# Fourteen and then sixteen matrix products that nobody reads, and two turns that wait for a smaller thing, in a decoder layer on eight cores

## The chip, the cores and the metric

The kernel runs on all 8 cores of one Trainium2 chip, one sequence of 512 tokens per core, with no exchange between the cores. The metric is the device time of the slowest core in microseconds (us). Cores 0 to 3 sit on one die, 4 to 7 on the other.

## The reference

Per core, x is 512 x 256 and the context 512 x 256, all in float32:

```python
x = layernorm(x + linear_attention(x))      # 16 heads of 64, elu+1 features, sigmoid gate, causal
x = layernorm(x + cross_attention(x, ctx))  # 16 heads of 16, softmax over 512 keys
x = layernorm(x + real(ifft(fft(x) @ (w_real + i*w_imag))) + bias)
```

The cross attention is softmax(q k^T / 4) v per head, with biases on q, k, v and the output. The last layer is folded into one real 256 x 256 matrix, the mix matrix, which the kernel builds itself from the weights and a table of waves.

## The kernel before

**Stages.** First come the weights and the linear attention, in eight units (two halves of 256 tokens by four quads of four heads). Then comes the cross attention: a loop of 32 steps, one for each of 8 groups (half of the tokens, four heads) and each of 4 tiles of 128 keys. A short tail projects, adds the residual, normalises and applies the mix matrix. The change touches the loop of steps and the tail.

**One step n of the loop on TensorE (PE).** Every engine has its own list in a written order, and waits on semaphores. PE's list is, in the order of the code:
- `scores_by_key(n)` (the products of line 732): scores of 128 keys against 256 queries for four heads, 50 rows of the array for each head, into two of the three banks PJ0, PJ1 and T0. ScalarE (ACT) takes the exponential of both banks (line 1037), which frees them.
- `scores_by_query(k)` for some steps (line 603): the same scores turned round, into S0 and S1 or T1. VectorE (DVE) takes the row maxima of them (line 1250). These maxima are subtracted in a later group, and are sent there as rows by small DMAs after `max_rows` (PE line 611, ACT line 951, DVE line 1256).
- `weigh(n - 1)` (line 746): the weights of the step before times the values, summed in bank OA, which uses columns 0 to 255 of its 512. It waits for the second exponential of step n - 1 and, at the first tile of a group, for ACT to have copied the last group's sums out of OA (`keep_sums`, line 1016).
- `turn_back` (line 756) at some steps: transposes of a group's sums into bank OB. DVE divides by the sum of weights (`normalise`, lines 1265 and 1267) and so frees OB and completes a part of `att_out`.

OB is also the bank of `max_rows`. So a semaphore count of OB stands for any of its uses, in order, and `evacuated_last(OB)` waits for the last one issued, whichever that is.

**The second half of the first layer.** It ends inside the loop. `out_project(7)` at step 2 (line 536) fills T1, DVE computes its norm in a chain of small operations (lines 1192 to 1210), ACT applies it (line 936), PE turns the result at step 4 (`turn_x1`, line 552), and at step 5 `project_queries` (line 575) makes the second half's queries. ACT writes these (line 923), SyncE (SP) and GpSimd (POOL) copy them into their places by DMA, and PE first reads them in `scores_by_query(16)` behind step 9's keys. DVE's list has the norm at step 2, ahead of the maxima of `scores_by_query(10)`, the product of step 3.

**The last steps.** At step 24 PE issues `max_rows(7)` into OB and then, behind `evacuated_last(OB)`, turns the first half of `att_out` (line 779, banks S1 and T1). Step 26 adds the residual (line 766) and projects (line 408 into ps_S). Steps 29 and 30 turn the next tiles. The residual of the other half, the bias (line 761) and the mix follow the loop.

The products of line 408 are float32r, of 128 rows by 128 columns with 256 moving columns. They have the shape and the type of the products that the change adds.

Of the kernel before, what the change touches and what calls it, by code (L numbers as in the profile page):

```python
# [11 lines left out]
P = 128  # L12
# [7 lines left out]
def decoder_kernel(nc, x, x_turned, ctx_turned, w_kv, w_vg, w_qk, w_out, w_qo, qk_bias, b_v, b_o, w_fold, f_bias,  # L20
# [10 lines left out]
    HALF = T // 2  # L31
    NG = 8
# [4 lines left out]
    with ExitStack() as stack:  # L37
        def sb(name, shape, dt=F32):
            return stack.enter_context(nc.sbuf_tensor(name, shape, dt))

        def sem(name):
            return stack.enter_context(nc.semaphore(name))
# [3 lines left out]
        wvg_hi, wvg_lo = (sb(n, [P, QUADS, NC, 512], F32R) for n in ("wvg_hi", "wvg_lo"))  # L46
# [32 lines left out]
        def ks_of(j, r, ts):  # L79
            n = 0 if j < 2 else 1 if j < 4 else 2  # L80
            return ks_parts[n][r, j - KEYS_FROM[n], ts]
# [49 lines left out]
        T0, T1, PJ0, PJ1, S0, S1, OA, OB = BANKS = ["T0", "T1", "PJ0", "PJ1", "S0", "S1", "OA", "OB"]  # L131
        ps = {b: stack.enter_context(nc.psum_tensor("ps_" + b, [P, 512], F32)) for b in BANKS}
# [4 lines left out]
        evacuated = {b: sem("evacuated_" + b) for b in BANKS}  # L137
# [109 lines left out]
        TURN_GATED, PROJECT_GATED, TURN_X1, PROJECT_QUERIES = 0, 2, 4, 5  # L247
        SPECTRUM_AT, MIX_AT = 7, 11
        TURN_ATT, PROJECT_ATT, TURN_X2, TURN_FIRST = 24, 26, 30, 29
        KEY_RING = [PJ0, PJ1, T0]  # L250
        QUERY_RING = [S0, S1, T1]
        TURN_BANKS = [S1, T1]
# [12 lines left out]
        def rows_of(m, n):  # L265
            return slice(m * ROWS, m * ROWS + n)
# [127 lines left out]
        def _(pe):  # L394
            uses = dict.fromkeys(BANKS, 0)

            def claim(bank):
                if uses[bank]:
                    pe.wait_ge(evacuated[bank], uses[bank])
                uses[bank] += 1  # L400

            def evacuated_last(*banks):
                for bank in banks:
                    pe.wait_ge(evacuated[bank], uses[bank])

            def three(out, lhs, rhs, start, stop):
                for n, (i, j) in enumerate(((0, 0), (0, 1), (1, 0))):
# [183 lines left out]
            def scores_by_query(k):  # L591
                u, j, t = row_unit(k)
                if k % (2 * PER_SIDE) == 0:
                    for m in range(SIDES):
                        if u == 0:
                            pe.wait_ge(keys_stacked[m], KEYS_IN_PLACE)
                        pe.wait_ge(queries_stacked[u][m], QUERIES_IN_PLACE)
                row_use[k] = []
                for m, bank in enumerate(row_banks(k)):
                    claim(bank)  # L600
                    row_use[k].append((bank, uses[bank]))
                    r = rows_of(m, STACK)
                    pe.matmul(ps[bank][:], qs[u][r, j, (t % 2) * P:(t % 2 + 1) * P], ks_of(j, r, slice(0, T)),  # L603
                              start=True, stop=True).then_inc(full_dve[bank], 1)

            def max_rows(grp, bank):
                for bank_used, use in row_use[4 * grp + 3]:
                    pe.wait_ge(evacuated[bank_used], use)
                claim(bank)
                for i in range(2):  # L610
                    last = pe.transpose(ps[bank][0:4, i * P:(i + 1) * P], rowmax[:, grp, i, :], ident)
                last.then_inc(full_act[bank], 1)
# [89 lines left out]
            def spectrum():  # L702
                claim(OB)
                for b in range(NC):
                    for a in range(NC):
                        last = pe.matmul(ps[OB][:, b * C:(b + 1) * C], folds[:, a, b * P:(b + 1) * P], waves[:, a, :],
                                         start=(a == b == 0), stop=(a == 1), skip_group_check=True)
                last.then_inc(full_act[OB], 1)

            def mix_matrix():  # L710
                claim(OB)
                for d in range(NC):
                    if d == 1:
                        scores_by_query(ROW_BESIDE_MIX)
                    for b in range(NC):
                        last = pe.matmul(ps[OB][:, d * C:(d + 1) * C], specT[:, b, d * P:(d + 1) * P], waves[:, b, :],
                                         start=(b == d == 0), stop=(b == 1), skip_group_check=True)
                last.then_inc(full_act[OB], 1)

            probs_use, sums_use = {}, {}  # L720

            def scores_by_key(n):
                grp, kt = STEPS[n]
                u, g = divmod(grp, 4)
                banks = [KEY_RING[(2 * n + m) % 3] for m in range(SIDES)]
                for bank in banks:
                    claim(bank)
                probs_use[n] = banks[1], uses[banks[1]]
                for jj in range(2):
                    for m, bank in enumerate(banks):  # L730
                        r = rows_of(m, STACK + 2)
                        last = pe.matmul(ps[bank][:, jj * HALF:(jj + 1) * HALF],  # L732
                                         ks_of(2 * g + jj, r, slice(kt * P, (kt + 1) * P)), qs[u][r, 2 * g + jj, :], start=True, stop=True, skip_group_check=True)
                        if jj == 1:
                            last.then_inc(full_act[bank], 1)

            def weigh(n):
                grp, kt = STEPS[n]
                pe.wait_ge(evacuated[probs_use[n][0]], probs_use[n][1])
                if kt == 0:  # L740
                    claim(OA)
                    sums_use[grp] = uses[OA]
                for jj in range(2):
                    for m in range(SIDES):
                        j = 2 * jj + m
                        last = pe.matmul(ps[OA][32 * j:32 * j + 32, 0:HALF], v2[:, kt, 4 * (grp % 4) + j, :],  # L746
                                         probs[:, n % 2, 2 * m + jj, :], start=(kt == 0), stop=(kt == NT - 1),
                                         skip_group_check=True)
                if kt == NT - 1:
                    last.then_inc(full_act[OA], 1)  # L750

            def turn_back(grp):
                pe.wait_ge(evacuated[OA], sums_use[grp])
                claim(OB)
                for i in range(2):
                    last = pe.transpose(ps[OB][:, i * P:(i + 1) * P], oT[:, grp % 2, i * P:(i + 1) * P], ident)  # L756
                last.then_inc(full_dve[OB], 1)
# [52 lines left out]
            for n, (grp, kt) in enumerate(STEPS):  # L810
                if kt == 0:
                    for m in range(SIDES):
                        pe.wait_ge(mrow_landed[m][grp % 2], 32 * (grp // 2 + 1))
                scores_by_key(n)
                if n in ROWS_AT:
                    scores_by_query(ROWS_AT[n])
                if n > 0:
                    weigh(n - 1)
                if n == SPECTRUM_AT:
                    spectrum()  # L820
                if n in TURN_STEPS:
                    turn_back(TURN_STEPS[n])
                if n in MAXIMA_AT:
                    max_rows(MAXIMA_AT[n], OB)
                if n == MIX_AT:
                    mix_matrix()
                if n == TURN_GATED:
                    turn_gated(LAST, OB)
                if n == PROJECT_GATED:
                    out_project(LAST)  # L830
                if n == TURN_X1:
                    turn_x1(1, T1)
                if n == PROJECT_QUERIES:
                    project_queries(1, T1)
                if n == TURN_ATT:
                    evacuated_last(OB)
                    for c in range(NC):
                        turn_tile(att_out, 0, c)
                if n == PROJECT_ATT:
                    begin_attention(0)  # L840
                    for c in range(NC):
                        project_turned(0, c)
                if n == TURN_X2:
                    pe.wait_ge(x2_ready, 1)
                    for c in range(NC):
                        turn_tile(acc, 0, c)
                if n == TURN_FIRST:
                    evacuated_last(OB)
                    turn_tile(att_out, 1, 0)
            begin_attention(1)  # L850
            project_turned(1, 0)
# [2 lines left out]
            add_bias(OUT_SUMS[0], fb_row[:])  # L854
            turn_back(NG - 1)
            add_residual(OUT_SUMS[0], 0, False)
            evacuated_last(OB)
            turn_tile(att_out, 1, 1)
            claim_sums(OUT_SUMS[1])
            add_bias(OUT_SUMS[1], fb_row[:])  # L860
# [11 lines left out]
        def _(act):  # L872
# [160 lines left out]
            for n, (grp, kt) in enumerate(STEPS):  # L1033
                for m in range(SIDES):
                    bank = KEY_RING[(2 * n + m) % 3]
                    full(bank)
# [419 lines left out]
```

## Time and profile before

| | |
|---|---|
| median of 3 runs | 216.83 us (215.83 to 217.28) |
| the profiled execution's own time | 216.65 us |
| its span on the slowest core (core 6), first to last instruction | 214.9 us |
| what lies outside the span | 1.75 us |
| spans of the eight cores | 211.2 to 214.9 us |
| PE, VectorE, ScalarE busy | 88%, 66%, 49% of the span |

A span is one core's time from its first to its last instruction. The granted clock is the share of full speed that TensorE's clock was given. It has two levels in every row, 1.00 (2.4 GHz) and 0.50 (1.2 GHz). A value between them is a mean over a stretch in which it changed. Times in the trace are counted from the start of the core's own span, and a start in one row less a start in another is a distance in the same core.

### The profile page before, as it was taken

How to read it: one execution, taken by the hardware profiler on the slowest of the kernel's cores; microseconds unless marked ns; L12 is line 12 of the kernel's file. 1: busy time of each engine (PE TensorE's matmuls, PEld its weight loads, DVE VectorE, ACT ScalarE, POOL GpSimd, SP SyncE). 2: the span in 40 equal slices, each digit the busy share in tenths (PEclk: the TensorE clock that was granted, in tenths of full speed). 3: DMA queues.
4: the chain of work that ended last, by engine and by line, in shares of the span. 5: the costliest groups of instructions: out<-in, count | busy, mean ns of one | idle time of the engine just before them, and what ended most of it. 6: DMA issues, size and time to landing. Idle time of an engine off the chain costs nothing.

```text
span 214.9 us, 3909 instructions; the slowest of 8 cores (211.2 to 214.9 us)
## 1 busy us (share of the span) xinstructions
PE 189.4 (88%) x1488; PEld 141.3 (66%) x1488; DVE 141.9 (66%) x340; ACT 104.4 (49%) x211; POOL 22.0 (10%) x40
## 2 busy tenths in 40 slices
PE   0499999999999999999998988698898997989960
PEld 0497998998878989888767945355453443556750
DVE  1258698968398588644956888657377996263383
ACT  3287556636345432542322063535647876568132
POOL 8400000000000000050000101015104111000000
PEclk9999999999999999999999999669999999699999
DMA  5999976369600000072000000006300000000002
GB/s 80 305 174 207 296 232 127 90 84 267 236 0 3 0 0 3 0 119 32 0 0 3 2 0 5 0 2 106 45 0 2 6 2 1 6 0 3 0 0 98
DMA packets 7102, 13.63 MB, mean 63 GB/s; under 512 B 1644, under 2 KB 2732, under 8 KB 7084
## 3 DMA queue, kind: packets, MB, share of 16 engines
q1 hardware_dynamic: 6012, 12.29, 22.2%
q0 software_dynamic: 928, 1.08, 4.4%
q8 instruction: 12, 0.20, 0.5%
q14 instruction: 6, 0.05, 0.1%
q10 hardware_dynamic: 144, 0.00, 0.0%
HBM read 9.57 MB, written 0.52 MB: 47 GB/s over the span
## 4 chain that ended last, share of the span: by engine, by line
PE 69%; DVE 12%; ACT 7%; DMA 6%; issue 3%; SPq 1%; ACTq 0%; DVEq 0%
PE ps_PJ L408 18%; PE ps_T L408 8%; PE ps_OA L746 6%; PE ps_S L603 4%; PE ps_OA L508 3%; DMA wqk_lo<-raw 3%; PE ps_S L461 3%; PE ps_PJ L732 3%; PE ps_OB L508 3%; DMA raw<-in_w_qk 3%; DVE rowmax L1250 3%; PE ps_OB L505 2%; ACT arena L1037 2%; PE ps_T L732 1%; PE ps_OB L756 1%
## 5 line engine op out<-in xcount | busy, mean ns | idle before, releaser
L1250 DVE TENSOR_REDUCE rowmax<-ps_S 128x1 f32<-128x512 f32 x53 | 34.5, 685 | 6.1 <-PE ps_S L603 5.3
L1037 ACT ACTIVATE arena<-ps_PJ 128x512 f32<-128x512 f32 x43 | 24.4, 593 | 17.2 <-PE ps_PJ L732 16.9
L408 PE MATMUL ps_PJ<-ta_hi,wqk_hi 128*128 128x256 f32 x64 | 20.4, 319 | 8.9 <-DVE wqk_lo L1102 8.5
L746 PE MATMUL ps_OA<-arena,v 128*32 128x256 f32 x256 | 21.8, 414 | 0.3 <-ACT arena L1016 0.3
L408 PEld LDWEIGHTS ps_PJ<-ta_hi,wqk_hi 128*128 128x128 f32 x64 | 13.1, 205 | 9.9 <-DVE wqk_lo L1102 8.7
L408 PE MATMUL ps_PJ<-ta_lo,wqk_hi 128*128 128x256 f32 x64 | 18.8, 294 | 0.0
L408 PE MATMUL ps_PJ<-ta_hi,wqk_lo 128*128 128x256 f32 x64 | 18.8, 294 | 0.0
L896 ACT ACTIVATE arena<-ps_PJ 128x512 f32<-128x512 f32 x16 | 9.6, 597 | 15.1 <-PE ps_PJ L408 15.0
L901 ACT ACTIVATE v<-ps_PJ 128x256 f32<-128x256 f32 x14 | 5.4, 385 | 20.7 <-PE ps_PJ L408 20.7
L1108 DVE SCALAR_TENSOR_TENSOR arena<-arena 128x512 f32<-128x512 f32 x16 | 11.1, 691 | 6.2 <-ACT arena L897 6.1
L1037 ACT ACTIVATE arena<-ps_T 128x512 f32<-128x512 f32 x21 | 12.5, 594 | 2.9 <-PE ps_T L732 2.8
L408 PEld LDWEIGHTS ps_PJ<-ta_lo,wqk_hi 128*128 128x128 f32 x64 | 13.2, 206 | 0.0
L408 PEld LDWEIGHTS ps_PJ<-ta_hi,wqk_lo 128*128 128x128 f32 x64 | 13.1, 204 | 0.0
L908 ACT ACTIVATE arena<-ps_T 128x512 f32<-128x512 f32 (+1 forms) x8 | 3.9, 492 | 16.6 <-PE ps_T L473 16.6
L408 PE MATMUL ps_PJ<-wvg_hi,ta_hi 128*128 128x512 f32 x28 | 11.7, 418 | 0.0
L408 PE MATMUL ps_PJ<-wvg_lo,ta_hi 128*128 128x512 f32 x28 | 11.1, 396 | 0.0
L408 PE MATMUL ps_PJ<-wvg_hi,ta_lo 128*128 128x512 f32 x28 | 11.0, 394 | 0.0
L1136 DVE TENSOR_TENSOR arena<-ps_S,ident_mask 128x512 f32<-128x512 f32 x16 | 10.3, 683 | 0.0
L285 POOL DMA_DIRECT2D wqk_hi<-raw x3 | 1.6, 545 | 84.4 <-ACT raw L923 84.4
L746 PEld LDWEIGHTS ps_OA<-arena,v 128*32 128x32 f32 x256 | 5.2, 110 | 7.6 <-issue 5.8
L897 ACT ACTIVATE arena<-ps_PJ 128x512 f32<-128x512 f32 x16 | 9.5, 593 | 0.0
L461 PE MATMUL ps_S<-arena 64*128 64x128 f32 x128 | 9.3, 285 | 0.0
(266 smaller groups left out, 479.8 us busy)
## 6 DMA issues: line engine op xcount, KB each, us to landing
raw<-in_w_vg SPq DMA_DIRECT2D x4, 512.0 KB, 14.4
raw<-in_w_qk SPq DMA_DIRECT2D x3, 512.0 KB, 15.9
raw<-in_w_out SPq DMA_DIRECT2D x4, 256.0 KB, 12.0
raw<-in_w_fold SPq DMA_DIRECT2D x2, 512.0 KB, 10.1
raw<-in_x_turned SPq DMA_DIRECT2D x2, 256.0 KB, 4.8
raw<-in_w_qk SPq DMA_DIRECT2D x2, 256.0 KB, 6.0
raw<-in_ctx_turned SPq DMA_DIRECT2D x1, 512.0 KB, 9.6
raw<-in_w_kv SPq DMA_DIRECT2D x2, 256.0 KB, 12.9
```

What stands on the lines that cost most here:

```text
L408: last = pe.matmul(out, lhs[i], rhs[j], start=start and n == 0, stop=stop and n == 2, skip_group_check=True)
L461: last = pe.matmul(ps[SB[h]][:, ch], k1[hd, i % 2, ch], q1[hd, i % 2, ch], start=True, stop=True)
L508: last = pe.matmul(o[:, h * V1:(h + 1) * V1], sT[:, h, ch], v1[:, i % 2, e, 2 * j + h, :], start=False, stop=True, skip_group_check=True)
L603: pe.matmul(ps[bank][:], qs[u][r, j, (t % 2) * P:(t % 2 + 1) * P], ks_of(j, r, slice(0, T)), start=True, stop=True).then_inc(full_dve[bank ...
L732: last = pe.matmul(ps[bank][:, jj * HALF:(jj + 1) * HALF], ks_of(2 * g + jj, r, slice(kt * P, (kt + 1) * P)), qs[u][r, 2 * g + jj, :], sta ...
L746: last = pe.matmul(ps[OA][32 * j:32 * j + 32, 0:HALF], v2[:, kt, 4 * (grp % 4) + j, :], probs[:, n % 2, 2 * m + jj, :], start=(kt == 0), s ...
L896: act.activation(e_part[:, side, :], ps[PJ[side]][:], ACT.Exp)
L897: act.activation(r_part[:, side, :], ps[PJ[side]][:], ACT.Relu).then_inc(elu_halves, 1)
L1037: act.activation(probs[:, n % 2, 2 * m:2 * m + 2, :], ps[bank][:].rearrange("p (h t) -> p h t", h=2), ACT.Exp, scale=QUERY_SCALE).then_inc ...
L1108: dve.scalar_tensor_tensor((q1, k1)[side][:, i % 2, :], e_part[:, side, :], 1.0, r_part[:, side, :], ALU.min, ALU.add).then_inc(evacuated[ ...
L1136: dve.tensor_tensor(sT[:, h, :].rearrange("p (c t) -> p c t", c=4), ps[SB[h]][:].rearrange("p (c t) -> p c t", c=4), causal.unsqueeze(1).t ...
L1250: dve.tensor_reduce(rowmax[:, 4 * u + j // 2, t % 2, at_col:at_col + 1], ps[bank][:], X, ALU.max).then_inc(evacuated[bank], 1)
```

## The change

`hold(times)` issues that many products on PE. Each multiplies a 128 x 128 piece of a weight by 256 columns of the same weight, over the whole array, into columns 256 to 511 of bank OA, which nobody reads. Fourteen of them stand in step 3 between `scores_by_key(3)` and `scores_by_query(10)`. Two stand ahead of each of the weighings 23 to 30, which PE issues in steps 24 to 31. In `weigh` the wait for the weights moves behind the claim of OA and behind these two products. The three waits for "the last use of OB" become waits for the use of OB by a named group's `turn_back`.

```diff
+        HOLD_IN, HOLD_BEHIND_GATED = range(23, 31), 3
...
-            def evacuated_last(*banks):
-                for bank in banks:
-                    pe.wait_ge(evacuated[bank], uses[bank])
...
+            def hold(times):
+                for _n in range(times):
+                    pe.matmul(ps[OA][:, HALF:2 * HALF], wvg_hi[:, 0, 0, 0:P], wvg_hi[:, 0, 0, HALF:2 * HALF],
+                              start=False, stop=True, skip_group_check=True)
+
             def weigh(n):
                 grp, kt = STEPS[n]
-                pe.wait_ge(evacuated[probs_use[n][0]], probs_use[n][1])
                 if kt == 0:
                     claim(OA)
                     sums_use[grp] = uses[OA]
+                if n in HOLD_IN:
+                    hold(2)
+                pe.wait_ge(evacuated[probs_use[n][0]], probs_use[n][1])
...
+            turned_back = {}
+
+            def attention_turned(grp):
+                pe.wait_ge(evacuated[OB], turned_back[grp])
+
             def turn_back(grp):
                 pe.wait_ge(evacuated[OA], sums_use[grp])
                 claim(OB)
+                turned_back[grp] = uses[OB]
...
                 scores_by_key(n)
+                if n == HOLD_BEHIND_GATED:
+                    hold(14)
                 if n in ROWS_AT:
                     scores_by_query(ROWS_AT[n])
...
                 if n == TURN_ATT:
-                    evacuated_last(OB)
+                    attention_turned(3)
...
                 if n == TURN_FIRST:
-                    evacuated_last(OB)
+                    attention_turned(5)
...
-            evacuated_last(OB)
+            attention_turned(NG - 1)
             turn_tile(att_out, 1, 1)
```

## Rows read from the trace of the kernel before

**Rows 1.** Spans and mean granted clock, two of the eight cores.
```profile
core 4: 211.4 us, clock 0.977
core 6: 214.9 us, clock 0.976
```
**Rows 2.** Core 6, stretches: length, busy of five engines, PEclk, DMA share, GB/s.
```profile
134.00:136.00 2.00, 0.05 (x1) 0.06 (x1) 1.79 (x9) 0.67 (x2) 0.00 (x0) 1.00 0.00 0
130.00:146.00 16.00, 13.54 (x76) 7.12 (x78) 9.98 (x29) 6.56 (x14) 2.01 (x4) 0.79 0.01 2
```
**Rows 3.** Core 6, PE in order of time: start, length, idle before in brackets.
```profile
131.98 0.55 PE L603 MATMUL ps_S<-ks_rest,wqk_hi 48*128 48x512 f32 x2
...
133.47 0.35 PE L732 MATMUL ps_T<-wqk_hi,wx_lo 50*128 50x256 f32 x1 [0.38 <-DMA wqk_hi<-raw]
...
135.95 1.39 PE L603 MATMUL ps_S<-ks_rest,wqk_hi 48*128 48x512 f32 x2 [1.97 <-DVE rowmax L1250]
...
143.90 1.13 PE L575 MATMUL ps_T<-arena,raw 128*128 128x256 f32 x4
```
**Rows 4.** Core 6, VectorE in order of time, the same stretch.
```profile
135.21 1.28 DVE L1250 TENSOR_REDUCE rowmax<-ps_S 128x1 f32<-128x512 f32 x2
```
**Rows 5.** Core 6, chain that ended last, its longest DMA piece.
```profile
146.89 6.56 DMA wqk_lo<-raw
```
**Rows 6.** Core 0, the same two PE operations as in group 3.
```profile
134.86 1.10 PE L603 MATMUL ps_S<-ks_rest,wqk_hi 48*128 48x512 f32 x2 [2.42 <-DVE rowmax L1250]
...
141.38 1.13 PE L575 MATMUL ps_T<-arena,raw 128*128 128x256 f32 x4
```
**Rows 7.** Core 0, stretches, columns as in group 2.
```profile
130.00:146.00 16.00, 12.88 (x83) 6.69 (x82) 11.64 (x33) 8.54 (x17) 3.39 (x7) 0.89 0.10 21
147.00:151.00 4.00, 4.00 (x16) 2.67 (x19) 0.35 (x1) 0.69 (x2) 0.00 (x0) 0.57 0.61 74
```
**Rows 8.** Core 0, PE in order of time, ahead of 147 us.
```profile
145.18 1.10 PE L603 MATMUL ps_S<-ks_rest,wqk_hi 48*128 48x512 f32 x2 [0.49 <-DVE rowmax L1250]
```
**Rows 9.** Core 6, PE in order of time, steps 24 to 31.
```profile
180.57 0.38 PE L611 MATMUL ps_OB<-ident_mask,rowmax 128*4 128x128 f32 x2
182.22 0.44 PE L779 MATMUL ps_S<-ident_mask,spare 128*128 128x128 f32 x2 [1.27 <-DVEq L1258]
...
190.56 0.35 PE L732 MATMUL ps_T<-wqk_lo,ks_rest 50*128 50x256 f32 x1 [0.20 <-ACT arena L1037]
...
192.58 0.64 PE L746 MATMUL ps_OA<-arena,v 128*32 128x256 f32 x8 [0.26 <-ACT arena L1016]
...
198.66 1.13 PE L761 MATMUL ps_T<-fb_row,ones_row 1*128 1x256 f32 x4
```
**Rows 10.** Core 6, a stretch after the wait of step 24, as in group 2.
```profile
184.00:188.00 4.00, 3.92 (x20) 2.63 (x21) 0.50 (x2) 1.52 (x3) 0.00 (x0) 0.57 0.02 4
```
**Rows 11.** Core 4, a stretch of the same steps.
```profile
178.00:195.00 17.00, 14.88 (x143) 8.81 (x142) 7.38 (x28) 12.49 (x26) 1.00 (x2) 1.00 0.01 3
```
**Rows 12.** Core 4, PE in order of time, the same steps.
```profile
180.12 0.44 PE L779 MATMUL ps_S<-ident_mask,spare 128*128 128x128 f32 x2 [1.27 <-DVEq L1258]
...
194.99 1.13 PE L761 MATMUL ps_T<-fb_row,ones_row 1*128 1x256 f32 x4
```
**Rows 13.** Core 6, ScalarE in order of time, step 24.
```profile
181.31 0.36 ACT L951 ACTIVATE raw<-ps_OB 4x256 fp32r<-4x256 f32 x1
182.70 0.38 ACT L885 ACTIVATE tb_hi<-ps_S 128x256 fp32r<-128x256 f32 x1 [1.03 <-PE ps_S L779]
```
**Rows 14.** Core 6, PE, a run of products of the added kind.
```profile
197.10 0.47 PE L408 MATMUL ps_S<-wx_hi,tb_hi 128*128 128x256 f32 x1
197.41 0.28 PE L408 MATMUL ps_S<-wx_lo,tb_hi 128*128 128x256 f32 x1
197.53 0.28 PE L408 MATMUL ps_S<-wx_hi,tb_lo 128*128 128x256 f32 x1
```
**Rows 15.** Core 6, PE weight loads and products of line 408, 187 to 190 us.
```profile
L408 PEld LDWEIGHTS ps_S<-wx_lo,tb_hi x4: 188/188/190, 187.8 to 188.8; 128*128 128x128 f32 x4
```

## The prediction

> **What bounds the kernel now.** I read the page first. PE is busy for 88% of the span, and the chain that ended last runs mostly over PE. So a saving must come from PE's waits or from its speed. The slowest core is core 6 with a span of 214.9 us; core 4 needs 211.4 [rows 1]. Its line of clock shows two dips, near 136 and near 184 us, so I read the stretches around them, PE's list in order of time, and the same stretches on other cores.
>
> The first dip starts in step 4. PE issues keys for that step, waits, and gets its next row scores only at 135.95, 1.97 us later, with another 0.38 us of idle ahead of the keys [rows 3]. The releaser is VectorE. Its list has the whole norm of the second half in front of the maxima, and these run from 135.21 to 136.49 [rows 4]. Between 134 and 136 PE works 0.05 us of 2 at clock 1.00. Over 130 to 146 the mean clock is 0.79, which makes (1 - 0.79) x 16 x 2 = 6.7 us at 1.2 GHz [rows 2]. They fall where PE is busy without a gap, on the way to the queries. The copies of these by DMA are the longest single piece of the chain, 6.56 us [rows 5]. What comes earlier ahead of them comes out earlier behind them.
>
> The second dip follows the wait of step 24: 1.27 us of idle at 180.95, released by line 1258, which is DVE's part of `max_rows(7)` [rows 9]. The turns read groups 0 to 3 of `att_out`, and these were complete six steps earlier. Between 184 and 188 the clock is 0.57, which is 3.4 us at 1.2 GHz [rows 10].
>
> **The wait of step 24.** `attention_turned(3)` asks for a use of OB from step 18, long over. The turns can then start right behind `max_rows(7)`, 1.27 us earlier. ScalarE is late next. Its row copy of `max_rows` ends at 181.67, and its copy of the turned tile began at 182.70 [rows 13]. With the turned tile there at 181.7, ScalarE and the exponentials behind it come 1.0 us earlier, and PE's step 26 waits on those. I take 1.0 (1.27 at most, 0.7 at least if the pair of weighing 23 pushes the turn). The other two changed waits name the use that was the last one anyway, and cost and bring nothing.
>
> **The price of a pair.** No whole-array product follows a 50-row product here. The nearest row is a run of line 408, the same shape and type. The first comes 0.31 us before the second, the next 0.12 us later [rows 14]. So a pair costs 0.24 us at least (two at 0.12), 0.43 as in that row, and 0.62 if both paid 0.31. I take 0.35, between the first two, as the pair has only one entry. Nothing below nothing: an added product frees no engine.
>
> Here the Trainium skill speaks against the change. The row of PE's weight loads has 0.188 us for one, while the products beside them start 0.12 us apart, so a load of all 128 rows runs beside a running product [rows 14, 15]. "TensorE: Matmul & The Clock Gate", Part 3: Packing small matmuls, says that a load overlaps a product in flight only where the row group differs. By that every added product would cost load plus stream, near 0.31 us. The trace does not bear it out for line 408. What it would give is a rival below.
>
> **Where the pairs lie.** Weighing 23: keys of step 24 and the weighing go to PE while ScalarE still has two exponentials, so the pair is hidden. Weighing 24: ScalarE is next with its two tile copies and an exponential, and PE was idle about 0.2 us there, so 0.15 is left. Weighings 26 and 27: each step has an idle of 0.20 us on an exponential, of which one row stands for three [rows 9], so 0.15 each. Weighing 25 has ready weights behind it and a chain of turn, residual and projection: 0.35. Weighing 28 is the first tile of a group. There the wait that ends last is ScalarE's copy out of OA (0.26 us of idle [rows 9]). The pair stands behind that claim, so it comes in full. 29 and 30 are in PE's densest part: in full. Together 4 x 0.35 + 3 x 0.15 = 1.85 us. The ends are 4 x 0.24 + 3 x 0.04 = 1.1 and 4 x 0.62 + 3 x 0.42 = 3.7.
>
> **The fourteen of step 3.** They take 0.31 + 13 x 0.12 = 1.9 us (1.7 without the entry). They push the scores of 131.98 to 133.9, which fills them before VectorE wants them at 135.21 [rows 3, 4]. The weighing and the keys of step 4 that stand behind them are done at about 135.0, before 135.95. ScalarE takes those keys only after it has applied the norm, for which VectorE's chain up to 135.2 must have ended. So the fourteen cost nothing. Without that cover (an entry of 0.31 for each, 4.3 us) the maxima would start 1.6 us late. They shorten the idle: from 2.35 us to about 0.9 ahead of the product of 135.95, and a further 0.3 between its two halves stays, since VectorE's maxima don't come sooner.
>
> **What the clock gives back.** Here cores are compared. Core 0 had the same stretch with a mean of 0.89, so 3.5 us at 1.2 GHz instead of 6.7 [rows 2, 7]. From the product after the wait to the last piece of the queries core 6 needs 143.90 - 135.95 = 7.95 us and core 0 141.38 - 134.86 = 6.52 [rows 3, 6]. So 3.2 us of low clock cost 1.43, which is 0.45 for one, and 6.7 cost 3.0. I take 2.8, because some waits on VectorE inside don't shrink. For the second dip core 4 is the measure. It had no low clock from 178 to 195 [rows 11], with the same wait of 1.27. From the first turn to the first bias it needs 194.99 - 180.12 = 14.87 us [rows 12], core 6 198.66 - 182.22 = 16.44 [rows 9]. The dip costs 1.57. With the wait gone and two products more in each step this stretch is the fuller of the two.
>
> **Sum.** 216.65 (the profiled execution, span 214.9 and 1.75 around it) - 2.8 - 1.57 - 1.0 + 1.85 = 213.1. That execution lies 0.18 under the median of 216.83, so against it the forecast is **213.3 us**. From no change a measurement of this kernel can tell about 1%, 2.2 us.
>
> **Rivals.**
> - A. One dip remains on the slowest core. For it: idle of 1.2 us stays ahead of 136.5, among small products (scores of 48 and 50 rows). Core 0 had a second dip at 147 to 151, mean 0.57 [rows 7], after no more than 0.49 us of idle before 145.18 and small products around it [rows 8]. There are eight cores and the slowest counts, and their dips don't come at the same place. Against it: five other waits of 0.2 to 0.5 us in the loop had none. It costs the 1.43 of rows 6 against rows 3: 214.7 us.
> - B. The fourteen do nothing for the clock, as they are dummy work of one kind with the idle behind them, and only the second part works: 213.3 + 2.8 = 216.1 us. Against it: the clock fell after idle, not after a kind of product.
> - C. Loads don't overlap (the rule above, as a mechanism of this kernel): each added product takes the 0.31 of rows 14. The fourteen last 4.3 us and push the maxima by 1.6, of which 1.2 reaches the queries. The pairs cost 3.7 instead of 1.85: 213.3 + 1.2 + 1.85 = 216.4 us.
> - D. Slower: the dips are set by something other than PE's gaps and all stay, and the pairs cost their 0.62. Only the wait's 1.0 is won: 216.83 - 1.0 + 3.7 = 219.5 us. It decides from 0.17 us for a pair, where seven pairs on the path eat the 1.0. Against it: both dips come behind the only two idle stretches over 1 us of the loop.
>
> **How the numbers follow.** The forecast has 0.46, A 0.29, B 0.08, C 0.07, D 0.04. A last 0.06 is for more than the forecast, pairs at 0.24 and both dips fully gone with the full 1.27: 212.0. The forecast's own range is 212.2 to 214.3. The range that should hold 8 in 10 takes in A with a pair price on its high side: 211.8 to 215.7. Faster by over 1% means under 214.66. That is 0.44 of the forecast's 0.46, the 0.06, about 0.20 of A (a middle core with a dip is still under core 6's time) and 0.02 of B and C: 0.72. Slower by over 1% is D: 0.04. The rest, 0.24, is within 1%.
>
> **What would show it.** In the profile after: the wait of 1.97 us at step 4 is under 1 us and the clock around 135 to 143 is 1.00 on most cores; the turns of step 24 follow `max_rows(7)` with no wait of 1.27, and the clock in steps 25 to 27 is 1.00; the fourteen start 0.12 us apart; a weighing with a pair comes 0.35 us later behind its keys than 0.43; the distance from gated turn to last maxima shrinks by 2.8. Wrong would be: a clock at 0.50 anywhere from 130 to 200 on the slowest core (A), a step 3 of over 2 us in added products (C), or pairs over 0.5 us.

## The result, and the profile after

The changed kernel needs 214.61 us against 216.73 us for the one before (medians of 10 runs each). The ratio is 0.989, with an interval of 0.986 to 0.991. Measured again with the last group of experiments (on chip 6; the chip of the first measurement is not on record), it was 216.0 against 216.98 us, a ratio of 0.994 (0.991 to 0.996). So the change makes the kernel 0.6 to 1.1% faster. The forecast was 213.3 us. In some executions of any kernel the cores of one die run slower, at a lower clock; the medians below take these in and the ratios leave them out, so a ratio can be lower than its two medians suggest.

The spans of the profiled execution, half of the cores, show the first surprise. The slowest core is another one now.

```profile
core 0: 213.1 us, clock 0.985
...
core 4: 211.6 us, clock 0.986
core 5: 209.4 us, clock 0.999
core 6: 211.2 us, clock 0.994
```

PE of core 6 in order of time answers [rows 3]. The lines of the code have moved: 602 is the scores by query, 574 the queries' projection, 739 the added products, 753 the weighing.

```profile
132.22 1.94 PE L739 MATMUL ps_OA<-wvg_hi 128*128 128x256 f32 x14
134.08 0.50 PE L602 MATMUL ps_S<-ks_rest,wqk_hi 48*128 48x512 f32 x2
...
136.09 1.09 PE L602 MATMUL ps_S<-ks_rest,wqk_hi 48*128 48x512 f32 x2 [0.50 <-DVE rowmax L1265]
...
141.09 1.13 PE L574 MATMUL ps_T<-arena,raw 128*128 128x256 f32 x4
```

Fourteen products take 134.08 - 132.22 = 1.86 us. Each of them has its own weight load, of 0.19 us, so the loads run beside the products:

```profile
L739 PEld LDWEIGHTS ps_OA<-wvg_hi x30: 186/190/193, 132.2 to 191.8; 128*128 128x128 f32 x30
```

The idle ahead of the product at 136.09 has shrunk from 1.97 to 0.50 us. From that product to the last piece of the queries it is now 141.09 - 136.09 = 5.00 us, against 7.95 of before. The stretches of the same core answer [rows 2, 10]: the clock is at 1.00 in both.

```profile
130.00:146.00 16.00, 14.83 (x106) 8.38 (x108) 12.68 (x35) 8.38 (x17) 4.61 (x8) 1.00 0.13 25
180.00:195.00 15.00, 14.92 (x135) 9.44 (x128) 6.19 (x25) 9.72 (x19) 0.16 (x1) 1.00 0.01 2
```

PE of core 6 in the last steps answers [rows 9]. Line 610 is `max_rows(7)`, 792 the turns, 731 the keys, 774 the bias.

```profile
177.99 0.38 PE L610 MATMUL ps_OB<-ident_mask,rowmax 128*4 128x128 f32 x2
178.20 0.38 PE L792 MATMUL ps_S<-ident_mask,spare 128*128 128x128 f32 x2
...
184.20 0.51 PE L731 MATMUL ps_PJ<-wqk_lo,ks_rest 50*128 50x256 f32 x4
184.64 0.51 PE L739 MATMUL ps_OA<-wvg_hi 128*128 128x256 f32 x2
185.07 0.64 PE L753 MATMUL ps_OA<-arena,v 128*32 128x256 f32 x8
...
195.04 1.13 PE L774 MATMUL ps_T<-fb_row,ones_row 1*128 1x256 f32 x4
```

The turns follow the maxima 0.21 us later, where it was 1.65. The pair comes 0.44 us behind its keys and the weighing 0.43 us behind the pair. A weighing used to stand where the pair stands now, so a pair costs 0.43 us. From the maxima to the bias it is 195.04 - 177.99 = 17.05 us. Before it was 198.66 - 180.57 = 18.09 on this core.

So core 6 fell from 214.9 to 211.2 us, by 3.7, where 3.5 was forecast for it. The kernel did not follow. Core 4 still has a dip (a stretch at clock 0.50), one that [rows 7, 8] had shown on core 0 before. Here are its PE at the scores of step 7 and the stretch behind:

```profile
143.38 1.30 PE L602 MATMUL ps_S<-ks_rest,wqk_hi 48*128 48x512 f32 x2 [0.48 <-DVE rowmax L1265]
```
```profile
144.00:148.00 4.00, 4.00 (x16) 2.35 (x17) 1.52 (x4) 0.03 (x1) 0.80 (x1) 0.57 1.07 126
```

Core 0 is slowest because it is late before the changed code begins. It had a dip in the loading (mean clock 0.66 from 18 to 23 us, first row below) and starts the gated turn at 126.80, where core 6 of before started it at 125.28. It falls behind between PE's 41st product (at 15.20 us, and at 15.45 on core 1) and the 101st (at 26.43, and at 23.82 on core 1). Most of that is lost by the 61st (19.83 and 18.22), one us into the dip, so the dip alone is not the cause, and what is stays open. In the loop core 0 has no dip.

```profile
18.00:23.00 5.00, 4.65 (x14) 3.72 (x15) 3.23 (x5) 2.23 (x5) 0.00 (x0) 0.66 0.96 315
```
```profile
126.80 0.66 PE L517 MATMUL ps_OB<-ident_mask,arena 128*128 128x128 f32 x4 [0.84 <-DVE arena L1166]
```

All eight cores can be split by such starts of PE operations. The ends of the stages below are the last gated turn (`turn_gated` in step 0), `spectrum` (step 7), `mix_matrix` (step 11) and the first bias. Times are in us, the lowest and the highest of eight cores in one execution each.

| | turn to spectrum | spectrum to mix | mix to bias | cores with a dip at 133 to 143 / 144 to 151 / 180 to 188 |
|---|---|---|---|---|
| before | 22.6 to 24.0 | 8.2 to 9.7 | 39.4 (no dip) to 41.0 | 8 / 1 / 5 |
| changed | 21.1 to 21.7 | 8.2 to 9.4 | 40.4 on all | 0 / 2 / 0 |

The middle column is the stage with the third dip: 8.2 to 8.6 without it, 9.1 to 9.8 with it. The mean span of the eight cores fell by 2.3 us (213.15 to 210.8), all of it in the first stage. The last stage, where the second half of the change lies, averaged 40.44 us before and 40.40 after.

### The profile page after: what moved, and what is told of

Read it like the earlier page. It is cut to its first block, busy times and chain, and to the rows that moved or that the text cites. A ratio compares the mean times of both kernels' runs of the same rounds, so it can differ in the third digit from the quotient of the medians.

```text
span 213.1 us, 3967 instructions; the slowest of 8 cores (209.4 to 213.1 us)
## 1 busy us (share of the span) xinstructions
PE 191.9 (90%) x1518; PEld 144.6 (68%) x1518; DVE 141.7 (66%) x340; ACT 104.3 (49%) x211; POOL 22.0 (10%) x40
## 4 chain that ended last, share of the span: by engine, by line
PE 67%; DVE 12%; DMA 9%; ACT 6%; issue 3%; SPq 1%; ACTq 0%; DVEq 0%
PE ps_PJ L407 16%; PE ps_T L407 7%; PE ps_OA L753 7%; DMA raw<-in_ctx_turned 6%; PE ps_S L602 3%; DMA wqk_lo<-raw 3%; PE ps_OA L507 3%; PE ps_S L460 3%; PE ps_OB L507 3%; PE ps_PJ L731 3%; DVE rowmax L1265 3%; PE ps_OB L504 2%; PE ps_T L731 2%; PE ps_OA L407 2%; PE ps_OA L739 1%
## 5 line engine op out<-in xcount | busy, mean ns | idle before, releaser
L753 PE MATMUL ps_OA<-arena,v 128*32 128x256 f32 x256 | 20.4, 391 | 0.0
```

## The experiments

Kernels of one group ran on the same chip and share the runs of the kernel before. All of them keep the changed kernel's `weigh`, in which the wait for the weights stands behind the claim of OA. Their lines are numbered as in the changed kernel.

**The parts one by one.** The first group has four kernels. The first has only the fourteen.

```diff
-        HOLD_IN, HOLD_BEHIND_GATED = range(23, 31), 3
+        HOLD_IN, HOLD_BEHIND_GATED = (), 3
...
             def attention_turned(grp):
-                pe.wait_ge(evacuated[OB], turned_back[grp])
+                pe.wait_ge(evacuated[OB], uses[OB])
```

> Only the fourteen products of step 3, with no pairs and the old waits for the last use of OB. My theory: they fill the idle of step 4, the clock stays at 1.00 from 130 to 143 us on most cores, and the distance from the gated turn to the spectrum shrinks from 24.0 to 21.1 us as in the changed kernel. The second dip stays. Time 213.8 to 214.8 us against 216.7 of before, since the slowest core may keep another dip. Rival (the fourteen do nothing, the pairs and the waits do it all): the distance stays at 24.0 and the time at 216 to 217.

It took 214.97 us, ratio 0.988 (0.983 to 0.993), 0.2 over the expected stretch. Six of eight cores had no dip at 130 to 143 and 21.1 to 21.5 us from turn to spectrum. Two had a dip that began earlier, at 127.5 and 128.7 us, and 23.7 us. Core 1 shows both halves: the first dip is gone, and the wait of 1.27 us and a dip behind it are still there, with 18.00 us from maxima to bias.

```profile
130.00:146.00 16.00, 14.81 (x108) 8.27 (x108) 12.76 (x35) 8.38 (x17) 4.66 (x8) 1.00 0.15 30
178.00:195.00 17.00, 15.46 (x132) 9.50 (x132) 7.14 (x27) 11.16 (x24) 1.01 (x2) 0.90 0.01 3
```
```profile
177.13 0.38 PE L610 MATMUL ps_OB<-ident_mask,rowmax 128*4 128x128 f32 x2
178.78 0.44 PE L792 MATMUL ps_S<-ident_mask,spare 128*128 128x128 f32 x2 [1.27 <-DVEq L1273]
...
195.13 1.13 PE L774 MATMUL ps_T<-fb_row,ones_row 1*128 1x256 f32 x4
```

But core 1 is the only core of this profile with the second dip. The other seven have the same wait, no dip behind it, and 16.4 us from maxima to bias. Core 2:

```profile
175.61 0.38 PE L610 MATMUL ps_OB<-ident_mask,rowmax 128*4 128x128 f32 x2
177.26 0.44 PE L792 MATMUL ps_S<-ident_mask,spare 128*128 128x128 f32 x2 [1.27 <-DVEq L1273]
...
192.06 1.13 PE L774 MATMUL ps_T<-fb_row,ones_row 1*128 1x256 f32 x4
```
```profile
178.00:195.00 17.00, 16.24 (x142) 10.20 (x143) 7.23 (x28) 11.38 (x24) 0.09 (x1) 1.00 0.01 3
```

So the theory of the first dip holds, and the forecast's rival B falls. The second dip follows its wait on some cores only: five of eight before, one of eight here. The second kernel has only the new waits.

```diff
-        HOLD_IN, HOLD_BEHIND_GATED = range(23, 31), 3
+        HOLD_IN, HOLD_BEHIND_GATED = (), -1
```

> Only the turns on their own sums' wait, no added product. My theory: the wait of 1.27 us at step 24 is gone, and with it the reason for the second dip, so from the last maxima to the first bias 15.5 us instead of 18.1 on a core with the dip and 16.5 on one without: time 214.1 to 215. Rival (the pairs are what holds the clock in steps 25 to 31): the dip stays, only 1.0 us is won, that distance is 17.1, and the time is 215.7.

It took 214.55 us, ratio 0.988 (0.983 to 0.993). None of its eight cores had the second dip, and mix to bias was 38.0 to 38.3 us. Core 1 again, stretches first (the first dip is still there, the second is not), then PE:

```profile
130.00:146.00 16.00, 13.58 (x76) 7.05 (x78) 10.10 (x29) 6.54 (x14) 2.01 (x4) 0.79 0.01 2
178.00:195.00 17.00, 16.03 (x154) 9.73 (x154) 9.41 (x33) 12.89 (x27) 1.01 (x2) 1.00 0.01 3
```
```profile
180.53 0.38 PE L610 MATMUL ps_OB<-ident_mask,rowmax 128*4 128x128 f32 x2
180.74 0.38 PE L792 MATMUL ps_S<-ident_mask,spare 128*128 128x128 f32 x2
...
195.69 1.12 PE L774 MATMUL ps_T<-fb_row,ones_row 1*128 1x256 f32 x4
```

That is 15.16 us from maxima to bias. A core of before with the wait and without a dip needed 16.53 (core 4). That is 1.37 us less, and the dip is gone with the wait, another 1.57 on a core that had it. Not all of the 1.37 is the wait of step 24. The kernel with only the fourteen has the old wait beside the moved one of `weigh`, and needs 192.06 - 175.61 = 16.45 on core 2. So the wait of step 24 is worth 16.45 - 15.16 = 1.29, and the other 0.08 goes with the move in `weigh`. The third kernel leaves the pairs out of the changed one.

```diff
-        HOLD_IN, HOLD_BEHIND_GATED = range(23, 31), 3
+        HOLD_IN, HOLD_BEHIND_GATED = (), 3
```

> The changed kernel without the eight pairs: the fourteen and the new waits stay. My theory: the pairs cost their 1.85 us and are not needed for the clock once the wait is gone, so the distance from the last maxima to the first bias is 15.5 us instead of 17.1, and the time is 212.6 to 213.2. Rival (the pairs hold the clock): a dip at 180 to 188 on most cores, which costs 1.57 and eats what the pairs cost, so 214.2 to 214.8, the same as the changed kernel.

It took 213.13 us, ratio 0.978 (0.973 to 0.982), against 0.989 and 0.994 for the changed kernel. No core dips behind step 24, mix to bias is 38.0 us on all eight, and from maxima to bias core 0 needs 191.32 - 176.15 = 15.17 us.

```profile
176.15 0.38 PE L610 MATMUL ps_OB<-ident_mask,rowmax 128*4 128x128 f32 x2
176.37 0.38 PE L792 MATMUL ps_S<-ident_mask,spare 128*128 128x128 f32 x2
...
191.32 1.12 PE L774 MATMUL ps_T<-fb_row,ones_row 1*128 1x256 f32 x4
```

The pairs cost 40.4 - 38.0 = 2.4 us on every core, and with the wait gone they buy nothing. Four of the eight cores still have a dip elsewhere, two near 125.5 us and two at 146. The fourth kernel has only the pairs.

```diff
-        HOLD_IN, HOLD_BEHIND_GATED = range(23, 31), 3
+        HOLD_IN, HOLD_BEHIND_GATED = range(23, 31), -1
...
             def attention_turned(grp):
-                pe.wait_ge(evacuated[OB], turned_back[grp])
+                pe.wait_ge(evacuated[OB], uses[OB])
```

> Only the eight pairs, with the old waits and without the fourteen. If the pairs hold the clock by themselves over an idle of 1.27 us: 216.7 - 1.57 + 1.85 = 217.0 us, with the distance from the last maxima to the first bias at 18.4. If they don't: dip and pairs both, 218.5 us, that distance near 20. In both the first dip stays, with 24.0 us from the gated turn to the spectrum.

It took 218.61 us, slower than before: ratio 1.005 (1.001 to 1.008). No core had the second dip, with an idle of 0.97 us still ahead of the turns, and mix to bias was 41.6 to 41.9 us. Core 1:

```profile
180.32 0.38 PE L610 MATMUL ps_OB<-ident_mask,rowmax 128*4 128x128 f32 x2
181.67 0.44 PE L792 MATMUL ps_S<-ident_mask,spare 128*128 128x128 f32 x2 [0.97 <-DVEq L1273]
...
198.56 1.13 PE L774 MATMUL ps_T<-fb_row,ones_row 1*128 1x256 f32 x4
```

So the pairs kept the clock up here, and they cost more than it gives: 18.24 us from maxima to bias (18.4 expected) against 18.09 with the dip. That they did it, and not chance, rests on little in this profile, as the same wait without them had five dips on eight cores and one on eight. The pair ahead of weighing 23 also shortens the wait itself, from 1.27 to 0.97 us. The other executions help. The time at low clock is 2 x (1 - mean clock) x span; it takes in the low clock behind PE's last product. Averaged over the cores of the executions that the ratios use, it is 11.45 us before, 9.88 with the new waits alone and 9.25 with the pairs alone, so the pairs leave no more of it than the removed wait does. The fourteen alone have 4.84 and the kernel without pairs 3.76. That is 1.1 us more, and an estimate from it is a second dip of 3.4 us on one core in three. The median is 1.6 us over the expected 217.0, while the ratio puts it only 1 us over before.

**The other places, the price, and the count.** The second group has four kernels, three of them on the base without pairs. First three products in step 7:

```diff
                 if n == HOLD_BEHIND_GATED:
                     hold(14)
+                if n == SPECTRUM_AT:
+                    hold(3)
```

> The kernel without pairs (213.1 us) with three more unread products in step 7, between the keys and the scores by query, where PE is idle for 0.48 us ahead of a dip at 144 to 149 us that two of its eight cores show. My theory: this dip is what keeps the slowest core up, and three products (0.31 + 2 x 0.12 = 0.55 us) fill that idle. Then no core shows a dip at gated turn + 20 us, the distance from the gated turn to the mix is 29.3 to 29.6 on all cores, and the time is 212.2 to 212.8. Rival (the slowest core is set by how late it gets through the loading at the start, not by this dip): the dip is gone but the time stays at 213.1.

The median was 213.06 us, ratio 0.974 (0.967 to 0.980), against 0.978 without the three. The dip is gone on all eight cores, and turn to mix is 29.3 to 29.6 us everywhere. Core 6, whose gated turn is late at 126.0, sets the span. Here are its three products, which fill the idle ahead of the scores, and the stretch behind:

```profile
144.96 0.62 PE L739 MATMUL ps_OA<-wvg_hi 128*128 128x256 f32 x3
145.51 1.09 PE L602 MATMUL ps_S<-ks_rest,wqk_hi 48*128 48x512 f32 x2
```
```profile
143.00:152.00 9.00, 8.13 (x61) 4.46 (x59) 4.28 (x10) 5.58 (x13) 3.35 (x5) 1.00 0.62 89
```

The dip is removed, but the time is open: the median is the rival's 213.1 and not the expected 212.2 to 212.8, the ratio is lower but rests on three executions, and the two intervals overlap. Then five more in step 0:

```diff
                 if n == TURN_GATED:
+                    pe.wait_ge(evacuated[OA], uses[OA])
+                    hold(5)
                     turn_gated(LAST, OB)
```

> The kernel before this one with five more unread products in step 0, ahead of the gated turn, where PE is idle for 0.84 us and where two of eight cores had a dip at 125 us. They take 0.31 + 4 x 0.12 = 0.8 us of that idle. My theory: no dip at 125 either, distance from the gated turn to the turn of x1 12.25 on all cores, and 0.2 to 0.5 us less than its neighbour in the slowest core. Rival: these dips are rare, and the time is the same within 0.3 us.

It took 211.52 us, ratio 0.972 (0.968 to 0.975). Its cores lie between 207.0 and 208.5 us. It has the lowest ratio here, 2.8% faster than before. What the five add is not shown. The ratio is 0.002 under its neighbour's, within both intervals, and the neighbour had no dip near 125 us either. Next, fours in place of pairs in the changed kernel:

```diff
                 if n in HOLD_IN:
-                    hold(2)
+                    hold(4)
```

> The changed kernel with four products ahead of each of the eight weighings instead of two. My theory: a pair costs an entry of 0.31 and 0.12 for the next, so a four costs 0.43 + 0.24 = 0.67, on the path in five and a half of the eight places (2.36 us measured for pairs, by 0.43 each). So mix to bias goes from 40.4 to 41.7 us and the time from 214.6 to 215.9. Rival (loads don't overlap, 0.31 for each): 40.4 + 8 x 2 x 0.31 = 45 at most, near 43.8 with five and a half, and 218.

It took 217.77 us, ratio 1.000 (0.997 to 1.004). Mix to bias is 42.3 us on all cores, 1.9 more than with pairs, where I expected 1.3. The time is 1.9 us over what I wrote. PE of core 0:

```profile
183.69 0.50 PE L731 MATMUL ps_PJ<-wqk_lo,ks_rest 50*128 50x256 f32 x4
184.12 0.74 PE L739 MATMUL ps_OA<-wvg_hi 128*128 128x256 f32 x4
184.79 0.64 PE L753 MATMUL ps_OA<-arena,v 128*32 128x256 f32 x8
```

A four costs 184.79 - 184.12 = 0.67 us, as expected. But 1.9 / 0.24 = 8, so the two further products come in full in all eight places, where pairs came in 2.4 / 0.43 = 5.5. The pairs had used up the slack. Last, seven products in step 3:

```diff
-                    hold(14)
+                    hold(7)
```

> The kernel without pairs, with seven products in step 3 instead of fourteen. PE's idle ahead of the product of 136 us becomes about 1.3 us instead of 0.5. My theory: the more of the idle is filled the fewer cores dip, so some cores show a dip at gated turn + 11 us (distance to the spectrum up to 24.0), others none (21.1), and the time is 213.6 to 214.8. Rival (any filling there is enough): no dip on any core and 213.1.

It took 214.59 us, ratio 0.986 (0.982 to 0.990). All eight cores dip, six of them for the full 6.8 us. Core 1, with PE and the stretch:

```profile
130.79 1.10 PE L739 MATMUL ps_OA<-wvg_hi 128*128 128x256 f32 x7
131.82 0.50 PE L602 MATMUL ps_S<-ks_rest,wqk_hi 48*128 48x512 f32 x2
...
134.66 1.39 PE L602 MATMUL ps_S<-ks_rest,wqk_hi 48*128 48x512 f32 x2 [1.34 <-DVE rowmax L1265]
```
```profile
130.00:146.00 16.00, 14.48 (x87) 7.54 (x86) 10.42 (x30) 7.59 (x16) 2.19 (x5) 0.79 0.03 8
```

With 1.34 us of idle left the seven bring nothing to the first stage (23.8 to 24.1 us on those six). The other two had 3.4 us of it and 22.6 to 22.7, as core 0 of before. I had expected some cores to escape.

**The dips that stay, tested on the changed kernel itself.** The third group has it again, and with it the same kernel with the three, and with the three and the five. Their edits are the two above.

> The changed kernel once more, as the measure for the two that follow on the same chip: 214.6 us, mix to bias 40.4 us on all cores, a dip at gated turn + 20 us on one to four cores.

It took 216.0 us, ratio 0.994 (0.991 to 0.996), 1.4 more than at first. Mix to bias was 40.4 us on all cores, and three cores had the dip at gated turn + 20 us. A fourth, the slowest, had a dip at 126 to 133 us and needed 23.7 us from turn to spectrum.

> The changed kernel, pairs and all, with three unread products in step 7. If the dip that stays at gated turn + 20 us is why the changed kernel missed 213.3, this one comes out 0.7 to 1.4 us under its neighbour, at 213.2 to 213.9. If the shortfall comes from how late a core gets through its loading, nothing changes, 214.6.

It took 214.69 us, ratio 0.990 (0.986 to 0.993). That is 1.3 us under its neighbour by the medians and 0.9 by the ratios, whose intervals just overlap. No core has a dip in the loop, and spectrum to mix is 8.2 to 8.6 us on all.

> The same with five more in step 0. If the dips at gated turn + 1.5 us matter for the slowest of eight cores, a further 0.3 to 0.7 us, 212.8 to 213.4; if not, as the one before. The gain of 2.4 us from leaving out the pairs would stand on top of it, 210.8, against 211.5 measured for that kernel.

It took 214.01 us, ratio 0.987 (0.984 to 0.990), a further 0.7 us by the medians. The two intervals overlap widely, so this second step is not shown. Both levels are 0.6 to 0.8 us over what I wrote, while their neighbour was itself 1.4 over.

## Why the prediction was right or wrong

The direction was right and the size too large: 3.4 us forecast against the median of before (216.73 - 213.3), 2.1 measured at first and 1.0 the second time. The first 214.61 lies above the forecast's own range (to 214.3) and inside the wide one (211.8 to 215.7). The 216.0 of the second time lies above both.

- **What bounds it.** Right for the first dip, on all eight cores. The second stood behind its wait on five of eight, and was gone wherever the wait was removed.
- **The first dip.** 2.8 us forecast. On core 6 turn to spectrum fell from 24.0 to 21.1, by 2.95. The comparison of two cores with different dips was a good measure.
- **The fourteen.** Forecast at no cost and 1.9 us long; 1.86 measured, behind the cover that was named. The idle left behind them was forecast at 0.9 us and is 0.50, which is what 2.35 - 1.86 gives. The seven show how little room there was.
- **The second dip.** 1.57 forecast from core 4 against core 6, and about the same again with the fourteen alone: 18.00 with it on core 1, 16.45 without on core 2.
- **The wait of step 24.** 1.0 forecast, 1.27 at most; 1.29 measured, and 1.37 with the moved wait in `weigh`, which had no term. I had let ScalarE's copy of the tile begin where the row copy of the maxima ends. The kernel without pairs has it begin 0.27 us behind that copy's start, on core 0 (line 966 is the row copy, 900 the tile copy):

```profile
176.89 0.36 ACT L966 ACTIVATE raw<-ps_OB 4x256 fp32r<-4x256 f32 x1
177.16 0.36 ACT L900 ACTIVATE tb_hi<-ps_S 128x256 fp32r<-128x256 f32 x1
```

  That is 1.01 us behind the maxima of 176.15, where before it was 182.70 - 180.57 = 2.13 [rows 9, 13], so 1.12 earlier. Where the rest of the 1.29 comes from is open.
- **The pairs.** 0.35 each and 1.85 together were forecast; 0.43 each and 2.4 together were measured. A pair costs in full what [rows 14] had, 0.31 and 0.12. I had gone below that row with no row that spoke for less. I had also called the pair of weighing 23 hidden, and it was not: mix to maxima is 23.3 us on all cores, where it was 22.9 to 23.15. The two errors, +0.37 and -0.5, nearly cancel. From mix to bias core 6 gained 0.66 (41.03 to 40.37) against the 0.72 forecast.
- **The step that missed** is the sum on core 6, taken as the sum of the kernel. Core 6 behaved as forecast, 3.7 us less. But the metric is the slowest of eight. The sum took 1.57 us for a dip that five of eight cores had. For the others (0, 4 and 5) the last part gives a loss of 0.7 to 1.0 us, since they pay for pairs and win back no dip, and over all eight it comes to nothing (40.44 and 40.40). The place of [rows 8] went on dipping on two to three cores, 1.4 us each. And how late a core comes out of the loading has no term: core 0 was slowest by that alone.
- **Rival A** had 0.29 and 214.7 us, and 214.61 was measured. That they meet is partly luck. A is a dip of 1.4 us that stays in the loop on the slowest core, and in the profile the slowest core has none. The dips at the place of [rows 8], which A had named, were on cores 4 and 7, 1.5 and 1.9 us shorter. The other place that it had named (behind the idle left ahead of 136.5 us) had no dip on any core. In the second measurement's profile the slowest core had its dip at 126 to 133 us, a place that nobody had named. Still, some dip on the slowest core is the usual case: its mean clock was 0.989 or less in eight of the ten executions. In the profile, cores with a dip show 0.985 to 0.987 and those without 0.993 or more. Where it lay in the nine executions that were not profiled is not on record. The three products of step 7 fit this, with 1.3 us by medians and 0.9 by ratios.
- **Rival C, loads that don't overlap.** By the Trainium skill, "TensorE: Matmul & The Clock Gate", Part 3: Packing small matmuls, a weight load overlaps a running product only where the row group differs, the part of the array's rows that an instruction uses. The trace disagrees: fourteen products over all rows took 1.86 us with fourteen loads of 0.19 among them, and each further product of a four took 0.12. If each paid for its load, the fourteen would last 4.3 us. What is extra is paid once for a group. **Rival D** fell too, in that both dips went. Its other half came true in the kernel with pairs alone, 0.5% slower than before. Its bound of 0.17 us for a pair is a slip: seven pairs eat 1.0 us at 0.14.

What stays open is how much of the 1.4 us between the two measurements of the changed kernel is the chip, and how much is where the dips happen to fall. Why the second dip takes some cores and spares others behind the same 1.27 us is open too. The spread of the loading, 122.8 to 127.3 us at the gated turn over all these runs, was not tried.

## What to carry to other kernels

Remove an idle stretch before you fill it. The wait that named too much was worth 1.29 us and its dip 1.57 where a core had one, while products that nobody reads bought the same 1.57 for 2.4. Filling pays where the engine waits anyway and the cover is checked from both sides, as in step 3. In step 7 it removed a dip of 1.4 us wherever a core had one, though the gain on the slowest core stayed near the noise. And where the metric is the slowest of several cores, work out the sum for each kind of core: find out on which cores a dip occurs, how often in several profiles, and which core will be slowest once it has gone.

## What the runs showed of the hardware

A dip doesn't need a long wait. One followed an idle of 0.48 us, with small products before and behind. Each of the nine profiles that left this place as it was has such a dip on one to four of eight cores (22 of 72). The four profiles with three full products there have none (0 of 32). Nor does a wait of one length decide it: behind the same 1.27 us of idle five of eight cores dipped in one profile and one of eight in another. Products that nobody reads can keep the clock up. With fourteen ahead of the idle of step 4 no core dipped behind it in nine profiles, while all eight did in each of four others, three without such products and one with seven. A group of such products between smaller ones costs 0.12 us for each and about 0.19 once: 0.43 for two, 0.67 for four, 1.03 for seven, 1.86 for fourteen.
